# A neighbour maximum in three steps instead of one, and its surroundings placed further forward

### What does this kernel compute?

```python
# layer 0
pri = -jnp.arange(N, dtype=jnp.float32)
scores = jnp.where(mask, pri, neg_inf)
vals, idx = jax.lax.top_k(scores, S)            # S = 25
valid = vals > neg_inf
feats = jax.vmap(lambda x, i: x[i])(X, idx)
feats = jnp.where(valid[..., None], feats, neg_inf)
agg = feats.max(axis=2)
agg = jnp.where((degree <= S)[..., None], jnp.maximum(agg, 0.0), agg)
out = relu(concatenate([X, agg]) @ W + b)
# layers 1 to 3, each head
e = leaky_relu(s1[:, :, None] + s2[:, None, :], 0.2)
attention = softmax(where(adj > 0, e, -9e15), axis=2)
h_prime = attention @ h
# around each layer
h = maximum(layernorm(x), 0); x = x + layer(h)
```

### What was edited?

A maximum over 23 gathered rows was one reduction that read the rows with a stride. It becomes an elementwise maximum of rows 0 to 10 with rows 12 to 22, written in place, one of the 12 rows left, six against six, and a reduction over the 6 rows left. The places of maxima, ranks, codes, lists and one-hot picks move as the dictionaries show. The third pair's ranks are computed in the accumulator banks at the head of the turn. List t of the later four waits by itself for the gather that reads the index buffer it writes.

```diff
-    AGG_JOIN = (2, 13)
+    AGG_JOIN = (2, 12)
-    TURNS = {(1, -1): 3, (1, 1): 4, (1, 2): 5, (1, 7): 6, (2, 0): 7, (3, 1): 8, (3, 2): 9, (3, 7): 10}
+    TURNS = {(1, 0): 4, (1, 1): 5, (1, 6): 6, (2, 0): 7, (3, 0): 8, (3, 1): 9, (3, 7): 10}
     RANKS = {
-        (1, 3): (4, (0, 1)), (1, 4): (4, (2, 3)), (2, 8): (6, (0, 1)), (2, 9): (6, (2, 3)),
-        (3, 4): (8, (0, 1)), (3, 5): (8, (2, 3)),
+        (1, 2): (4, (0, 1)), (1, 3): (4, (2, 3)), (2, 7): (6, (0, 1)), (2, 8): (6, (2, 3)),
+        (3, 3): (8, (0, 1)), (3, 4): (8, (2, 3)),
     }
-    NEAR = {(1, 5): (4, 5), (2, 10): (6, 7), (3, 6): (8, 9)}
-    CODES = {(1, 0): 2, (1, 1): 3, (1, 6): 4, (2, -1): 5, (2, 12): 6, (2, 15): 7, (3, 7): 8}
-    LISTS = {(1, 0): 2, (1, 2): 3, (1, 6): 4, (2, -1): 5, (2, 12): 6, (2, 15): 7, (3, 7): 8}
-    MAXIMA = {(1, 0): 0, (1, 7): 1, (2, 0): 2, (2, 7): 3, (3, 0): 4, (3, 1): 5, (3, 7): 6}
-    ONE_HOTS = {(1, 4): 0, (1, 6): 1, (2, 11): 2, (2, 13): 3}
+    NEAR = {(1, 4): (4, 5), (2, 9): (6, 7), (3, 5): (8, 9)}
+    CODES = {(1, 5): 4, (2, 10): 6, (3, 6): 8}
+    LISTS = {(1, 0): 3, (1, 6): 4, (2, -1): 5, (2, 11): 6, (3, -1): 7, (3, 6): 8}
+    MAXIMA = {(1, 2): 0, (2, 0): 1, (2, 3): 2, (2, 7): 3, (2, 14): 4, (3, 1): 5, (3, 7): 6}
+    ONE_HOTS = {(1, 5): 0, (2, -1): 1, (2, 10): 2, (2, 12): 3}
...
 # VectorE, list_sets
+                if t >= T // 2:
+                    old = t - T // 2
+                    of_slot = len(range(old % SLOTS, T, SLOTS))
+                    dve.wait_ge(gather_done[old % SLOTS], b * (16 * FIRST * of_slot) + 16 * FIRST * (old // SLOTS + 1))
                 dve.wait_ge(codes_ps, n + 1)
...
 # VectorE, take_maximum
-                nc.vector.tensor_reduce(agg[:, t % (T // 2), :], gathered[:, t % SLOTS, :].rearrange("p (k c) -> p c k", k=FIRST),
+                rows = gathered[:, t % SLOTS, :].rearrange("p (k c) -> p k c", k=FIRST)
+                left = FIRST
+                for _ in range(2):
+                    pairs = left // 2
+                    step(nc.vector.tensor_tensor(rows[:, 0:pairs, :], rows[:, 0:pairs, :], rows[:, left - pairs:left, :],
+                                                 ALU.max))
+                    step.settle()
+                    left -= pairs
+                nc.vector.tensor_reduce(agg[:, t % (T // 2), :], rows[:, 0:left, :].rearrange("p k c -> p c k"),
                                         AX.X, ALU.max).then_inc(gather_free, 1)
...
 # VectorE, attention, layer 1 (marks of tiles 2 and 3 leave it)
                     part_last(b + 1)
-                    for t in (2, 3):
-                        mark_near(b + 1, t)
...
 # VectorE, turn, ahead of attention
                     if more:
                         beside(b, layer, -1, more2)
+                        if layer == 1:
+                            for t in (2, 3):
+                                mark_near(b + 1, t)
+                            list_sets(b + 1, 2)
...
 # ScalarE, attention, layer 1
                     norm(xc, h, 0, range(T // 2))
+                    if more:
+                        for r in range(4):
+                            keep_rank(b + 1, 2, r, ps_acc)
                 keep_turned(b, layer, 0, hT)
-                if more and layer == 1:
-                    for r in (0, 1):
-                        keep_rank(b + 1, 2, r)
...
 # TensorE, attention
-                for half in range(2):
+                for half in range(int(layer == 1), 2):
...
                     turn_features(b, layer, half, h, b * (3 * T) + (B + layer - 1) * T)
                     if more and not half:
-                        if layer == 1:
-
-                            pe.wait_ge(sage_used, 2 * b + 2)
-                            for r in (0, 1):
-                                rank(b + 1, 2, r)
-                        elif layer == 2:
+                        if layer == 2:
+                            make_codes(b + 1, 5)
...
                         else:
+                            make_codes(b + 1, 7)
...
+                if more and layer == 1:
+                    make_codes(b + 1, 2)
+
+                    pe.wait_ge(rank_kept, 2 * (b + 1) * T + 8)
...
                 if more and layer == 1:
-                    for r in (2, 3):
-                        rank(b + 1, 2, r)
+                    pe.wait_ge(exp_in_ready, b * 6 + 2)
+                    make_codes(b + 1, 3)
...
 # TensorE, turn
             def turn(b, more, more2):
+                sage_agg(b, 0)
+                if more:
+                    turn_mask(b + 1, 3)
+
+                    pe.wait_ge(sage_used, 2 * b + 1)
+                    for r in range(4):
+                        rank(b + 1, 2, r, ps_acc)
+                turn_features(b, 1, 0, h, b * (3 * T) + B * T)
                 sage_agg(b, 1)
...
-                if more:
-                    sage_agg(b + 1, 0)
```

More of the change, by code:

```diff
@@ L625, in beside @@
             def beside(b, layer, i, more2):
+                for t in NEAR[layer, i] if (layer, i) in NEAR else []:
+                    for at in ahead(b, t, more2):
+                        mark_near(*at)
+                for at in ahead(b, LISTS[layer, i], more2) if (layer, i) in LISTS else []:
+                    if LISTS[layer, i] == T:
+                        next_rows()
+                    list_sets(*at)
                 if (layer, i) in UNIT_MAXIMA:
@@ L630, in beside @@
                     pick(b + 1, ONE_HOTS[layer, i])
-                for t in NEAR[layer, i] if (layer, i) in NEAR else []:
-                    for at in ahead(b, t, more2):
-                        mark_near(*at)
                 if (layer, i) in MAXIMA:
                     take_maximum(b + 1, MAXIMA[layer, i])
[L636 to L639, removed]
             def attention(b, layer, more, more2):
@@ L909, in _ @@
                 for t in range(2):
-                    if pair > 1:
-                        take_maximum(0, 2 * pair - 4 + t)
                     list_sets(0, 2 * pair + t)
+                if pair > 1:
+                    take_maximum(0, 2 * pair - 3)
                 for b in batches:
                     build_sets(b)
+                if pair < 3:
+                    take_maximum(0, 2 * pair - 2)
             part_remainder(0)
@@ L925, in _ @@
                     pick(0, u + 2)
+                if u == 1:
+                    take_maximum(0, 4)
             for pair in range(T // 2):
@@ L928, in _ @@
             join(0, 0)
-            take_maximum(0, 4)
             take_maximum(0, 5)
@@ L972, in keep_and_cast, with keep_rank @@
                     cast_mask(*at)
-            def keep_rank(b, t, r):
+            def keep_rank(b, t, r, src):
                 pair = b * (T // 2) + t // 2
@@ L981, in keep_rank @@
                 nc.scalar.activation(ranks[:, t // 4, 2 * r:2 * r + 2, t % 4 * P:(t % 4 + 2) * P],
-                                     ps_s[:, r % 2, :].rearrange("p (j n) -> p j n", n=2 * P), ACT.Copy)\
+                                     src[:, r % 2, :].rearrange("p (j n) -> p j n", n=2 * P), ACT.Copy)\
                   .then_inc(rank_kept, 1)
@@ L1081, in turn @@
             def turn(b, more, more2):
+                if more:
+                    keep_and_cast(b, 3, more2)
                 for layer in (1, 2, 3):
@@ L1092, in turn @@
                                 for r in rounds:
-                                    keep_rank(*at, r)
+                                    keep_rank(*at, r, ps_s)
                         scale_halves(b, layer, i)
@@ L1120, in keep_ranks @@
                 for r in range(4):
-                    keep_rank(b, t, r)
+                    keep_rank(b, t, r, ps_s)
             cast_mask(0, 0)
@@ L1162, in turn_mask, with rank @@
                 ins.then_inc(mask_ps, 1)
-            def rank(b, t, r):
+            def rank(b, t, r, dst):
                 pair = b * (T // 2) + t // 2
@@ L1172, in rank @@
                     for k in range(j + 1):
-                        ins = nc.tensor.matmul(ps_s[:, r % 2, j % 2 * 2 * P:(j % 2 + 1) * 2 * P].rearrange(
+                        ins = nc.tensor.matmul(dst[:, r % 2, j % 2 * 2 * P:(j % 2 + 1) * 2 * P].rearrange(
                             "p (t n) -> p t n", t=2),
@@ L1272, in beside @@
                         for r in rounds:
-                            rank(*at, r)
+                            rank(*at, r, ps_s)
             def attention(b, layer, more, more2):
@@ L1413, in _ @@
             for r in range(4):
-                rank(0, 0, r)
+                rank(0, 0, r, ps_s)
             pe.wait_ge(diag_ready, 10)
@@ L1437, in _ @@
                 for r in range(4):
-                    rank(0, t, r)
+                    rank(0, t, r, ps_s)
                 make_codes(0, t)
@@ L1443, in _ @@
             turn_early(0, 1)
+            turn_agg(0, 0)
             pe.wait_ge(rank_kept, 2 * T)
@@ L1448, in _ @@
                 unit(0, u)
-            turn_agg(0, 0)
             turn_mask(1, 0)
@@ L1453, in _ @@
```

(3 more changed lines are left out.)

### What does the profiler show before the change?

The page is one execution under the profiler, slowest core; times in us unless marked ns, Lnnn a source line. Parts: engine busy times, 40 slices in busy tenths (PEclk is TensorE's granted clock), DMA queues, the critical chain, the costliest instruction groups (busy, mean ns, idle before and its releaser), DMA issues.

```text
span 2445.3 us, 50653 instructions
## 1 busy us (share of the span) xinstructions
PE 1518.8 (62%) x19639; PEld 1210.1 (49%) x19669; DVE 1669.2 (68%) x3877; ACT 1057.8 (43%) x2129; POOL 1501.3 (61%) x1486
## 2 busy tenths in 40 slices
PE   1313456874667647776568747775668847676675
PEld 1201344753555535654546626654537625555565
DVE  5245667766786767875786766875687767875664
ACT  1221155543364244643454343642455443742463
POOL 3777677747676567757677467747677476743000
PEclk7556668986788758877778758887779867877787
DMA  5665332324322333224332333225232332221000
GB/s 171 188 184 150 72 92 59 57 60 87 75 60 55 72 67 77 56 61 89 73 60 58 69 70 73 56 51 95 68 68 50 70 80 65 51 41 34 1 3 10
DMA packets 104988, 175.95 MB, mean 72 GB/s; under 512 B 27282, under 2 KB 68884, under 8 KB 102676
## 3 DMA queue, kind: packets, MB, share of 16 engines
q0 software_dynamic: 47104, 96.56, 21.6%
q1 hardware_dynamic: 57620, 75.84, 9.4%
HBM read 147.13 MB, written 25.17 MB: 70 GB/s over the span
## 4 chain that ended last, share of the span: by engine, by line
PE 35%; DVE 35%; issue 12%; ACT 12%; DMA 3%; POOL 2%; SPq 1%; DVEq 0%; ACTq 0%; POOLq 0%
PE ps_acc L1372 10%; ACT edges L1008 5%; PE ps_s L1173 5%; DVE agg L552 5%; PE ps_acc L1318 4%; PE ps_acc L1380 4%; DVE edges L656 3%; PE ps_x L1283 3%; DVE top L527 2%; DVE part L734 2%; PE ps_x L1211 2%; DMA adj_in<-in_adj_dram 2%; DVE edges L668 2%; DVE codes L530 2%; PE ps_acc L1385 2%
## 5 line engine op out<-in xcount | busy, mean ns | idle before, releaser
L438 POOL DMA_INDIRECT gathered<-h_table,index x1472 | 1498.8, 1018 | 729.3 <-issue 439.2
L1372 PE MATMUL ps_acc<-part,edges 128*128 128x129 bf16 x6144 | 446.4, 236 | 140.4 <-DVE edges L659 140.4
L1372 PEld LDWEIGHTS ps_acc<-part,edges 128*128 128x128 bf16 x6144 | 405.4, 105 | 175.4 <-DVE edges L659 140.0
L1380 PE MATMUL ps_acc<-part,edges 128*128 128x66 bf16 x6144 | 309.6, 198 | 124.6 <-DVE edges L668 115.5
L1073 ACT ACTIVATE cols<-ps_acc,t_neg 128x33 f32<-128x33 f32 (+1 forms) x384 | 128.9, 345 | 538.2 <-PE ps_acc L1372 378.2
L1380 PEld LDWEIGHTS ps_acc<-part,edges 128*128 128x128 bf16 x6144 | 271.6, 101 | 144.0 <-DVE edges L668 85.8
L552 DVE TENSOR_REDUCE agg<-gathered 128x128 f32<-128x2944 f32 x64 | 330.3, 5172 | 8.2 <-DMA gathered<-h_table,index 8.2
L1385 PE MATMUL ps_acc<-npart,mask 128*128 128x66 bf16 x3072 | 272.6, 200 | 0.0
L1008 ACT ACTIVATE edges<-ps_x,s_steep 128x1024 bf16<-128x1024 f32 x224 | 235.9, 1121 | 60.7 <-PE ps_x L1283 50.3
L966 ACT ACTIVATE near<-ps_mask 128x1024 bf16<-128x1024 bf16 x64 | 65.8, 1028 | 321.8 <-PE ps_mask L1161 316.3
L1173 PE MATMUL ps_s<-near,minus_one 128*128 128x256 bf16 x896 | 152.9, 306 | 51.4 <-ACT ranks L981 51.4
(11 more groups left out here) (149 smaller groups left out, 2430.6 us busy)
## 6 DMA issues: line engine op xcount, KB each, us to landing
adj_in<-in_adj_dram SPq DMA_DIRECT2D x64, 512.0 KB
gathered<-h_table,index POOLq DMA_INDIRECT x1472
h_table<-edges SPq DMA_DIRECT2D x16, 1024.0 KB, 6.4
edges<-in_x_dram SPq DMA_DIRECT2D x8, 512.0 KB, 8.0
h_plain<-edges SPq DMA_DIRECT2D x32, 128.0 KB, 7.8
x_next<-h_plain SPq DMA_DIRECT2D x8, 512.0 KB, 4.3
h<-h_plain SPq DMA_DIRECT2D x8, 512.0 KB, 4.2
x_next<-in_x_dram SPq DMA_DIRECT2D x8, 512.0 KB, 4.4
```

Source lines behind the costliest of these rows:

```text
L438: nc.gpsimd.indirect_dma_start(out=gathered[:, t % SLOTS, k * C:(k + 1) * C], out_offset=None, in_=rows, in_offset=bass.IndirectOffsetOnAx ...
L1372: ins = nc.tensor.matmul(acc[:, side * D1:(side + 1) * D1], edges[:, 2 * side, j, t * P:(t + 1) * P], part[:, k, at:at + D1], start=(j == ...
L1380: nc.tensor.matmul(acc[:, g * 2 * D1:(g + 1) * 2 * D1], edges[:, g0 + g, j, t * P:(t + 1) * P], part[:, k, at:at + 2 * D1], start=(j == g ...
```

### What were the times without the change?

| what | before |
|---|---|
| time, median of 3 runs | 2442.59 us (2442.29 to 2444.88) |
| the profiled execution's own time | 2447.03 us |
| its span | 2445.3 us |
| TensorE matmul busy | 1518.8 us (62%) |
| VectorE busy | 1669.2 us (68%) |
| ScalarE busy | 1057.8 us (43%) |
| GpSimd busy | 1501.3 us (61%) |
| VectorE, 64 maxima | 330.3 us |
| share of the maxima in the chain of waits | 5% of the span |

### Faster or slower?

The kernel now needs 5.5% less time.

The changed kernel takes 2310.17 us (median of 4 runs, 2302.79 to 2316.51) beside 2443.74 us for the kernel before: ratio 0.945, 95% interval 0.9419 to 0.9481, some 134 us less. The span of the profiled execution went from 2445.3 to 2301.1 us.

The account below looks back on a forecast made before the run. No engine alone was taken to set the pace, but hand-overs between engines, with VectorE's pieces a large part. 2442.6 - 26 (cheaper maxima) - 38 (moved work) = 2378 us, 8 times in 10 within 2335 to 2425 us.

Parts of the forecast that it names:

- The price of a maximum: VectorE's maximum as two elementwise steps and a pass over six rows: 4.1 us, 1.1 us less than before.
- The rival: VectorE's pass costs mostly per output, a maximum becomes 5.6 us, lists delay critical work: near 2460 us; chance of slower 0.08.
- What that is worth: Maxima on the chain of waits, 24 of the 64, each 1.1 us cheaper: 26 us saved.
- the term for the moved work: Lists 2 and 7 fill VectorE's wait for ScalarE's copies, third ranks move: 5.5 of possible 9 us, seven turns, 38 us.
- The list of tile 7: List 7 placed in VectorE's 17.6 us a turn of waiting for ScalarE's copies of wh; about 4.5 us a list.
- The lists in layer 1: List 2 placed where VectorE waited for ScalarE's copies of wh; about 4.5 us, counted within the 5.5 us a turn.
- The ranks at the head of the turn: Third ranks go where TensorE waits for the last maximum; counted within the 5.5 us a turn, no size of their own.
- The gathers: Later maxima 0, 1 and 2 hold back gathers, but GpSimd is idle for 39% of the span: put at nothing.

### Why was the prediction wrong?

Forecast were 2378 us, between 2335 and 2425; measured were 2310. The direction and the price of the cheaper maximum were right. The size of the moved work was not: of about 134 us saved, 64 were foreseen, 26 for cheaper maxima and 38 for moved work.

- **The price of a maximum: right, with two small errors that cancel.** Estimated were 1.61, 0.95 and 1.35 us for the two elementwise steps and the reduction, and 0.2 us for the waits between them, 4.1 us in all instead of 5.18. Measured were 1.618, 0.958 and 1.478 us, and 4.12 us from start to end: the reduction costs 0.13 us more, and the waits nearly nothing. The rival, a reduction that pays mostly for its outputs and a maximum of 5.6 us, falls.
- **What that is worth: right for the kernel before, twice too much for the changed one.** The forecast counted 24 of 64 maxima as lying on the chain of waits, 26 us. The kernel before with the cheaper maximum alone saved 24 us, and its turns took 2.7 us less each, where three maxima to a turn make 3.3. On top of the new places it brings about 11 us (122 us saved with the places alone, 134 with both), probably since VectorE had more slack there.
- **The step that failed is the term for the moved work**: 5.5 us in each of seven turns, 38 us, taken as somewhat more than half of the time of two lists that fill a wait of VectorE. The changed kernel with the old maximum, all else as changed, saved 122 us, three times that.
- **The main cause of the outcome** is where the small pieces stand in each engine's order: 122 of the 134 us come without the cheaper maximum. A piece of VectorE ahead of one that TensorE or the next norm waits for delays it by up to its whole length. TensorE's waits for a list, a near mark and the last maximum fell from 318 to 64 us in the whole span, though others grew: for the split edges from 140 to 189 us, and the ranks that moved to the head of the turn wait 62 us there. Nothing but putting near marks and lists ahead of folds, picks and maxima within the same place, on the kernel before, saved 34 us; TensorE's wait for one list in one turn was cut from 7.75 to 2.75 us, the length of the maximum of 5.08 us that had stood in front. The forecast had no term for it, though the reordered calls stood in the diff. Nothing but moving the transposes of mask tile 3 and of the first half of layer 1's features ahead of TensorE's wait for the last maximum saved 17 us; no term either.
- **The moves before the first turn: put at nothing, without a reason.** The first turn began at 266.2 us instead of 287.2, and the second 31.3 us sooner, where a later turn gains 19.9. So some 11 us came from ahead of the steady turns, seen in the traces and not tried by a run.
- **The list of tile 7, moved behind the norm that layer 3's features wait for, fills a wait: right in kind, its size in the changed kernel hidden.** The forecast put a list at 4.5 us and took about half; in the trace it is 3.6 us long. With all places of layer 1 back in the changed kernel, the stretch from layer 2's last product to layer 3's features was 8.9 us instead of 13.9, the list's whole length and more; VectorE's idle time there fell from 7.03 to 1.99 us in the turns looked at. In the changed kernel itself the stretch is 12.2 us, only 1.7 us less than before, since maximum 4 now stands ahead of that norm.
- **The lists in layer 1: near.** Lists and codes of tiles 2 and 3, put back together in the loop of layer 1, cost 22 us of the gain, some 3 us a turn; the forecast had half of its 5.5 us a turn for list 2.
- **The ranks at the head of the turn: wrong in weight.** The forecast leaned on TensorE's wait for the last maximum there. With these lists and the ranks of the third pair of tiles back the kernel kept 108 us of the gain, with the lists alone back 112: 4 us at most, which is within the noise, because the head gave back what the stretch behind it lost.
- **The gathers, put at nothing: right within some 18 us.** VectorE's waits for a gather rose from 8.2 us in two to 26.1 us in three waits, 13.2 us in the first turn's head, where they took back part of what was won ahead of it, and the rest in the seventh turn and the last graph's head. The maxima's new places give nothing: with the old ones in the loops the kernel took 2301.8 us.
- **The clock: not in the forecast.** TensorE's mean granted clock rose from 0.78 to 0.81 over turns 2 to 6, and its busy time there fell by 3.4 us a turn. With the cheaper maximum alone the clock stayed at 0.78, with the places alone it was 0.81 too. No run separates it from the places.

The parts that were tried reach as far as this: 34 (near marks and lists first) + 17 (features ahead) + 24 (cheaper maximum) = 75 us, and the places of layer 1 together are worth some 15 us (134 less the 118 that stay with all of them back). The remaining 44 us are the places of layers 2 and 3 and the order before the first turn; with the cheaper maximum at its 11 us on the new places they would be 57. That part is argued from the traces and not shown: with layer 1 all back, layer 2 to the turn's end took 161.2 us instead of 168.1, but in the changed kernel 165.8. Sums of such parts are rough here: undoing layer 1's groups one by one costs 28 us in all, undoing them together 15 us. Which places make up the rest stays open.

### What carries over to other kernels?

Where no engine is busy all the time, price a move by whose successor waits, not by the share of the chain that the moved piece has. Here a maximum in front of an awaited list cost its full length of 5 us, and behind it nothing that the time shows; a kernel with 34% of its chain on the gathers was no slower than one with 5%. Look for such pairs by the wait row and then the timeline around one of them, within one place as well as between places. A wait row that shrinks is not yet a gain: of 102.6 us less for the last maximum, 61.0 us came back as a wait for another piece. Undo moves singly and all together: here undoing four groups of moves at once cost 15 us, while one swap of calls within a place brought 34 us.

### What did the runs show of the hardware?

A float32 reduction that reads with a stride of 512 bytes costs 1.76 ns an element over 23 rows (5180 ns for 2944) and 1.92 ns over 6 (1478 ns for 768), while a contiguous two-input maximum in float32 costs 1.15 ns (1618 ns for 1408) and 1.25 ns (958 ns for 768). From the two sizes each, the reduction costs 1.70 ns an element and 0.17 us fixed, the two-input step 1.03 ns and 0.17 us. Both reductions have 128 outputs, so these cost 0.17 us at most: the price goes by element and hardly by output. Whether the stride or the kind of instruction makes the element dearer was not tried.

GpSimd's work grew although its instructions stayed the same. The mean of a gather instruction rose from 1018 to 1075 ns, and GpSimd's busy time from 1501.3 to 1584.8 us; with the cheaper maximum alone on the kernel before it was 1540.1 us, and with the places alone, without a two-input step in the maximum, 1546.2 us. So the steps are one part of it, and what the places do is another that is not explained. The timeline of the changed kernel at one first step of a maximum:

```profile
1060.08 1.63 DVE L560 TENSOR_TENSOR gathered<-gathered 128x1408 f32<-128x1408 f32 x1
...
1060.20 2.31 POOL L438 DMA_INDIRECT gathered<-h_table,index  x1 [0.30 <-issue]
```

Half of all gathers take 0.94 us or less; this one began inside the step and took 2.31. Worked out from all starts and durations, the 58 gathers that began while such a step ran took 1.22 to 2.41 us, 1.64 in the mean, and the 194 that began inside the old reduction in the kernel before 0.94 to 0.95 us. The Trainium skill, "SBUF — State Buffer", section "Who interferes with whom", says that a VectorE instruction with two SBUF inputs contends with a GpSimd instruction that reads SBUF, and that `tensor_reduce` never contends on trn2. The trace agrees on both, if a gather, which takes its row numbers from `index` in SBUF, is counted as such a reader: 1.64 us beside the two-input step, 0.94 us beside the reduction. Here it cost little: GpSimd is busy for 69% of the span, and VectorE waited for gathers 18 us more in all.
